# Graph network on one core: the edge stage's messages multiplied on two engines and stored through two queues

## The edit

Of the 28 batches, those with m % 3 == 2 (9 batches: 2, 5, ..., 26) are multiplied on GpSimd, the other 19 on VectorE as before; each engine has its own semaphore. Batches with even m are stored by SyncE, those with odd m by ScalarE, which issues the store of batch m - 2 before it makes its two copies for batch m. The number of buffers stays three, so that all of GpSimd's batches lie in buffer 2. ScalarE's two copies are unchanged.

```diff
-        msg_ready, den_ready = sem("msg_ready"), sem("den_ready")
+        msg_dve, msg_pool, den_ready = sem("msg_dve"), sem("msg_pool"), sem("den_ready")
@@ sync
-            for m in range(NM):
-                sp.wait_ge(msg_ready, m + 1)
+            for m in range(0, NM, 2):
+                if m % 3 == 2:
+                    sp.wait_ge(msg_pool, m // 3 + 1)
+                else:
+                    sp.wait_ge(msg_dve, m - m // 3 + 1)
                 sp.wait_ge(den_ready, m + 1)
                 sp.wait_ge(w_ready, m + 1)
                 sp.dma_start(rows[:, m * JM:(m + 1) * JM, :], msg[:, m % MR, :, :]).then_inc(stored[m % MR], 16)
@@ gpsimd
+            pool.wait_ge(ex_ready, 1)
+            pool.wait_ge(v_ready, NT)
+            for m in range(2, NM, 3):
+                if m >= MR:
+                    pool.wait_ge(stored[m % MR], 16 * (m // MR))
+                part = slice(m * JM, (m + 1) * JM)
+                nc.gpsimd.tensor_tensor(
+                    msg[:, m % MR, :, 0:D].rearrange("p j (h c) -> p j h c", c=HC),
+                    v[:, part, :].rearrange("p j (h c) -> p j h c", c=HC),
+                    fm[:, :, part].rearrange("p h j -> p j h").unsqueeze(3).to_broadcast([P, JM, HEADS, HC]),
+                    ALU.mult).then_inc(msg_pool, 1)
@@ scalar
-            for m in range(NM):
+            rows = C.msga[0:EDGES, :].rearrange("(p j) f -> p j f", j=EB)
+            for m in range(NM + 2):
+                if m >= 2 and m % 2 == 1:
+                    o = m - 2
+                    if o % 3 == 2:
+                        act.wait_ge(msg_pool, o // 3 + 1)
+                    else:
+                        act.wait_ge(msg_dve, o - o // 3 + 1)
+                    act.wait_ge(den_ready, o + 1)
+                    act.wait_ge(w_ready, o + 1)
+                    act.dma_start(rows[:, o * JM:(o + 1) * JM, :], msg[:, o % MR, :, :]).then_inc(stored[o % MR], 16)
+                if m >= NM:
+                    continue
                 if m >= MR:
                     act.wait_ge(stored[m % MR], 16 * (m // MR))
@@ vector
             for m in range(NM):
+                if m % 3 == 2:
+                    continue
                 if m >= MR:
                     dve.wait_ge(stored[m % MR], 16 * (m // MR))
                 part = slice(m * JM, (m + 1) * JM)
                 V.tensor_tensor(msg[:, m % MR, :, 0:D].rearrange("p j (h c) -> p j h c", c=HC),
                                 v[:, part, :].rearrange("p j (h c) -> p j h c", c=HC),
                                 fm[:, :, part].rearrange("p h j -> p j h").unsqueeze(3).to_broadcast([P, JM, HEADS, HC]),
-                                ALU.mult).then_inc(msg_ready, 1)
+                                ALU.mult).then_inc(msg_dve, 1)
```

## The computation

```python
q = (x @ Wq + bq).reshape(n, H, C)            # H = 8 heads, C = 16
k_j = k[src] + e
alpha = jnp.einsum('ehc,ehc->eh', q[dst], k_j) / jnp.sqrt(jnp.float32(C))
amax = jax.ops.segment_max(alpha, dst, num_segments=n)
ex = jnp.exp(alpha - amax[dst])
denom = jax.ops.segment_sum(ex, dst, num_segments=n)
msg = (v[src] + e) * (ex / (denom[dst] + 1e-16))[:, :, None]
out = jax.ops.segment_sum(msg.reshape(-1, H * C), dst, num_segments=n)
```

## Baseline

| | us |
|---|---|
| time before, median of 3 | 5220.11 (5214.17 to 5224.04) |
| profiled execution, its own time | 5223.83 |
| its span in the profile | 5222.0 |
| VectorE busy over the span | 2979.5 (57%) |
| GpSimd busy over the span | 2975.4 (57%) |
| ScalarE busy over the span | 2067.6 (40%) |

### One profiled run, no edit

One profiled execution on the slowest core, in us unless ns is written; L12 is line 12 of the kernel. 1 busy time (PEld: TensorE's weight loads), 2 busy tenths in 40 slices (PEclk: granted clock), 3 DMA queues, 4 the chain that ended last, 5 costly groups with the idle time before them and its releaser, 6 DMA issues. The chain is left out here.

```text
span 5222.0 us, 69477 instructions
## 1 busy us (share of the span) xinstructions
PE 4151.1 (79%) x18116; PEld 2796.4 (54%) x18116; DVE 2979.5 (57%) x10134; ACT 2067.6 (40%) x5016; POOL 2975.4 (57%) x3075
## 2 busy tenths in 40 slices
PE   2566767767998499989999799998898856666777
PEld 2344444444555366644444377776788833435665
DVE  4333357761222799955555433332677779985676
ACT  0122234441111233345555455554222257773444
POOL 0677677767775133322222365553777667766776
PEclk9788889896777799999999899999999977766666
DMA  9677767762221566644444355554899967765555
GB/s 320 161 210 209 219 180 212 209 188 56 55 55 44 188 171 172 176 125 145 143 144 145 117 159 163 163 163 136 271 308 310 290 181 209 210 189 136 157 159 146
DMA packets 1146046, 913.22 MB, mean 175 GB/s; under 512 B 147201, under 2 KB 1005212, under 8 KB 1145657
## 3 DMA queue, kind: packets, MB, share of 16 engines
q1 hardware_dynamic: 1012745, 663.81, 42.9%
q0 software_dynamic: 94288, 206.16, 14.6%
q10 hardware_dynamic: 38624, 38.82, 2.4%
HBM read 572.26 MB, written 361.84 MB: 179 GB/s over the span
## 5 line engine op out<-in xcount | busy, mean ns | idle before, releaser
L1229 POOL DMA_INDIRECT ga_win<-scratch_big,c_idx x392 | 372.3, 950 | 246.5 <-issue 96.4
L1229 POOL DMA_INDIRECT gb_win<-scratch_big,c_idx x392 | 382.1, 975 | 128.3 <-issue 119.6
L621 POOL DMA_INDIRECT sa_win<-scratch_big,c_idx x392 | 372.4, 950 | 127.1 <-issue 115.9
L1229 POOL DMA_INDIRECT gc_win<-scratch_big,c_idx x392 | 372.2, 950 | 125.9 <-issue 117.1
L1229 POOL DMA_INDIRECT sb_win<-scratch_big,c_idx x392 | 371.9, 949 | 125.9 <-issue 117.0
L1229 POOL DMA_INDIRECT po_win<-scratch_big,c_idx x392 | 371.7, 948 | 125.2 <-issue 113.3
L2592 POOL TENSOR_TENSOR ff_small<-ff_small,ff_half_pow 128x4 f32<-128x4 f32 x98 | 98.8, 1008 | 540.1 <-DVE ff_small L2560 540.1
L1417 POOL TENSOR_TENSOR at_sumT<-at_outT,at_xT 128x512 f32<-128x512 f32 x98 | 151.8, 1549 | 408.5 <-DVE at_hT L1549 304.9
L1675 PE MATMUL ga_prow<-c_wg,ga_h1T 128*128 128x256 f32 x1568 | 354.6, 379 | 1.8 <-ACT ga_outb L1716 1.8
L1675 PEld LDWEIGHTS ga_prow<-c_wg,ga_h1T 128*128 128x128 f32 x1568 | 297.8, 190 | 84.3 <-issue 48.8
L1716 ACT ACTIVATE ga_outb<-ga_prow,c_dinv 128x256 f32<-128x256 f32 x392 | 153.8, 475 | 271.7 <-PE ga_prow L1675 271.7
(11 more groups left out here) (563 smaller groups left out, 11197.6 us busy)
## 6 DMA issues: line engine op xcount, KB each, us to landing
scratch_big<-ga_outb SPq DMA_DIRECT2D x98, 512.0 KB, 3.5
gb_rin<-scratch_big SPq DMA_DIRECT2D x98, 512.0 KB, 5.7
at_win<-scratch_msga SPq DMA_DIRECT2D x392, 68.5 KB, 1.9
scratch_big<-in_x ACTq DMA_DIRECT2D x1, 25088.0 KB, 91.5
sa_xT<-in_xT SPq DMA_DIRECT2D x98, 256.0 KB, 3.3
scratch_sT<-sa_hT SPq DMA_DIRECT2D x98, 256.0 KB, 3.6
scratch_big<-sa_hrow SPq DMA_DIRECT2D x98, 256.0 KB
sb_hT<-scratch_sT SPq DMA_DIRECT2D x98, 256.0 KB, 3.9
```

The costliest lines, as they stand in the source:

```text
L621: pool.indirect_dma_start(out=win[:, k, b, :], out_offset=None, in_=C.big[0:B2, :], in_offset=bass.IndirectOffsetOnAxis(ap=C.idx[:, 0, at: ...
L1229: pool.indirect_dma_start(out=win[:, k, b, :], out_offset=None, in_=table, in_offset=bass.IndirectOffsetOnAxis(ap=idx[:, at:at + 1], axis= ...
```

## A guess before measuring

The prediction took the loop as bound by its stores, with the change adding a slower chain through buffer 2: nine turns end at about 1756 us instead of 1747.5, so 5220.1 + 8.8 = 5229 us, range 5218 to 5243.

## Timing with the edit

New time over old: 1.0016, so close to no change.

| | before | after |
|---|---|---|
| median of 19 runs each, us | 5222.33 (5214.17 to 5235.83) | 5230.8 (5220.85 to 5241.07) |
| ratio, 95% interval | | 1.0016 (1.0009 to 1.0024) |
| profiled execution, own time, us | 5223.83 | 5228.89 |
| its span, us | 5222.0 | 5227.1 |

The change makes the kernel slower by 0.16%, about 8.5 us. The forecast was 5229 us, 8.8 us above its own starting point of 5220.1.

A forecast was written before the change was run, and what follows sets the result against it.

The forecast's parts named there:

- the loop is bound by its stores: Message loop, 1713 to 1745 us: DMA engines busy 0.98 at 386 GB/s, VectorE 27.3 of 32 us; the end hardly moves.
- a second issuing queue adds no bandwidth: Message loop's stores: issuing from two queues adds no bandwidth; at best the end hardly moves.
- the turn of the shared buffer is the new chain: Buffer 2 in the message loop: nine GpSimd turns of 4.6 to 6.2 us, most likely 5.2, end at about 1756 us.
- The multiply: GpSimd's multiply of 896 elements within a buffer 2 turn: 1.8 to 2.7 us, estimated 2.2, against VectorE's 1.09.
- The store with its handover: Rest of a buffer 2 turn: 2.6 to 3.3 us for the store and an estimated 0.2 us of handover.
- the stages behind start later by the same amount and are otherwise unchanged: Stages after the message loop: start 8.8 us later, like the loop's end, and are otherwise unchanged.

## Looking back

### Why the prediction held, and where its sum was off

The measure here is the stretch from the end of the exponential to the first instruction of the next stage: 39.3 us before, 49.0 after the change, each read from one trace. The main cause of the slowdown is that all nine GpSimd batches use one of the three message buffers. Each waits for the store of the last, and a turn of that buffer takes 4.5 us in steady state, where three batches took 3.8 us before. With the GpSimd multiplies as in the change and all stores on one queue, the stretch was 49.3 us and the kernel still slower by 0.13% (0.04 to 0.22%); with the changed kernel given a fourth buffer, the last store landed 38.3 us after the exponential in place of 45.0 (before: 38.1). The fourth buffer also lets one more store be under way; no run separates this from the sharing.

- That the loop is bound by its stores, so that less work on VectorE gains nothing: right. The DMA engines were busy 0.98 of the loop before, at 386 GB/s. After the change they no longer were (0.81), as GpSimd's chain set the pace. With a fourth buffer under the changed kernel they were busy all of a stretch of 32 us, at 395 GB/s, and the last store still landed no earlier than before. The Trainium skill's DMA: Bandwidth & Descriptors (Specifications) gives a fabric ceiling of 435 GB/s for the 16 engines; no run here came near it: 16 us late in the loop moved at most 402 GB/s.
- That a second issuing queue adds no bandwidth: right, and it cost a little. With the stores alone split between two engines, the DMA engines were busy 0.91 of the loop (362 GB/s) and the stretch grew by 2.2 us, which is within the error of the timed ratio (0.9999, from 0.9990 to 1.0008).
- That the turn of the shared buffer is the new chain: right in kind, its size was guessed high. The multiply was put at 2.2 us and measured 1.77, just under the range (1.8 to 2.7). The forecast took the middle between two other GpSimd operations; the one that fits is the multiply with one broadcast input, as here, at 896 x 1041 / 512 = 1.82 us. The store with its handover was put at 3.0 us and took 2.7. So a turn was put at 5.2 us and is 4.5 in steady state, which over nine turns is 6.3 us too much. Two slow turns at the start (5.4 and 7.1 us) took 3.5 of that back, and the last store, that of VectorE's last batch, landed about 1 us behind the ninth turn. Together this makes 6.9 us later, where 8.8 was forecast.
- The slow start came from two things that the forecast left out. GpSimd and VectorE held each other up in their first multiplies (2.67 us in place of 1.77, and 2.66 in place of 1.09), and ScalarE issued the store of GpSimd's second batch 2.3 us after it was ready, because it stood in order behind a copy that waited for another store. The split of the stores is not to blame for the slow start as a whole: with all stores on one queue the first turn alone took 8.4 us, and the last store landed about 45.3 us behind the exponential, just as late.
- That the stages behind start later by the same amount and are otherwise unchanged: this is the step that failed. GpSimd leaves a block through a drain, the instruction that closes its part, and in this block, where it issued gathers, the drain ends 6.6 us after its last instruction, be it a gather, a multiply or a wait. Before, those 6.6 us ran while VectorE was still forming the scores, over 30 us ahead of the exponential. With multiplies for GpSimd behind the gathers, the drain moved to the end of the loop and held the next stage 2.8 us more. Three runs show it. With a wait alone added to GpSimd in the kernel before, the drain was 6.6 us, and the stretch grew by 3.9 us. With an explicit drain behind the gathers of the changed kernel, the stretch shrank by 2.9 us. With that and a fourth buffer it was 39.5 us, about the 39.3 of before. What the fourth buffer gives by itself was not measured; in that run the first 3.6 us moved 137 GB/s in place of 179, an estimated loss of 0.4 us that a faster loop later (402 in place of 392 GB/s) made good.

So 6.9 us of later stores and 2.8 us of drain make 9.7 us in the trace. The timed difference is 8.5 us, with an interval of 4.7 to 12.5, so the times alone can't tell 6.9 from 8.8 or 9.7. The mechanism of the loop was forecast; that the sum came so near was luck, since a term too large by 1.9 us stood beside a missing one of 2.8.

### What to carry to other kernels

Before work is moved to another engine, look at what the loop waits for: with the DMA share at 0.98 there was nothing to win. When every third batch goes to a slower engine and three buffers turn, they meet in one buffer, and its turn (multiply plus store) must be held against the loop's own pace; here a fourth buffer, over which every third batch spreads, took that chain away. An engine that idled through the end of a stage may have used that time for its wind-up, so when it gets late work, look at its drain, or pay it early with an explicit drain behind the gathers.

### What the runs showed of the hardware

GpSimd's drain in the edge stage, which issues indirect gathers, ends 6.6 us after the engine's last instruction: behind the last gather in the kernel before (1668.24 to 1674.85), behind the last multiply, some 80 us after the gathers, in the changed kernel (1748.0 to 1754.65), and behind a bare wait (6.58 us). With one explicit drain already made behind the gathers, the next ended within 0.1 us of the last multiply. In the stages where GpSimd issued no gathers, it was short too. These are the drains of the attention and the feed-forward stage in the kernel before, whose last elementwise instructions (1.3 and 1.0 us) start at the same times, 2227.3 and 2971.7:

```profile
L1338 POOLq DRAIN  x1: 1361/1361/1361, 2227.3 to 2227.3; - x1
...
L2347 POOLq DRAIN  x1: 1142/1142/1142, 2971.7 to 2971.7; - x1
```

What the engine does in those 6.6 us no run shows.

Multiplies that read two tiles from on-chip memory exclude each other on VectorE and GpSimd in these traces. This is VectorE's second multiply in the changed kernel, begun while GpSimd's first was running (1706.78 to 1709.45):

```profile
1707.74 2.66 DVE L1242 TENSOR_TENSOR es_gx<-es_v,es_fm 128x896 f32<-128x896 f32 x1
```

It ends 0.95 us after GpSimd's, nearly its whole 1.09 us. GpSimd's own took 0.90 us longer than the 1.77 that it takes alone, as VectorE's first had begun 0.05 us ahead of it. Of VectorE's later multiplies, one that began at 1713.39, while GpSimd's second ran until 1713.95, took 1.51 us and so ended 0.95 us behind it too. The Trainium skill's SBUF — State Buffer (SBUF: two separate sides) says that the pair of ports that the two engines share is an exclusive lock for such instructions, whoever starts first, and these rows agree. With a fourth buffer and the early drain the stretch was back at 39.5 us, so in this loop the delay cost no more than what that buffer may have given.
